# Compressed interaction network with a dense tower: three a banks and two d banks in PSUM, where there were two and three

### What is the reference?

```python
e = jnp.stack([tbl_0[ids[:, 0]], ..., tbl_31[ids[:, 31]]], axis=1)     # (1024, 32, 32)
x0 = prev = e
for W in (filter_0, filter_1):            # (32*32, 128), (32*128, 128)
    z = jnp.einsum('bhd,bmd->bhmd', x0, prev)
    b, h, m, d = z.shape
    cur = jax.nn.relu(jnp.einsum('bpd,pn->bnd', z.reshape(b, h * m, d), W))
    prev = cur
    outs.append(cur)
z = jnp.sum(jnp.concatenate(outs, axis=1), axis=-1)                    # (1024, 256)
h = jnp.concatenate([z, dense_ctx], axis=1)
h = jnp.maximum(h @ W_top1 + b_top1, 0.0)
h = jnp.maximum(h @ W_top2 + b_top2, 0.0)
y = h @ W_top3
```

### Which lines change?

PSUM bank counts of the two kinds are exchanged, so the a group of position n waits for the scaling of n-3 and no longer n-2, and the d group for the mix of n-2 and no longer n-3. The bank numbers are shifted, and the waits of the first groups of the run follow, as does the bank in which the second half of the first samples is transposed.

```diff
-A_BANKS, D_BANKS = 2, 3
+A_BANKS, D_BANKS = 3, 2
...
-        first_turn = (z_bank[:, :], d_bank[FIRST_BANK][:, :, :].rearrange(flat))
+        first_turn = (z_bank[:, :], a_bank[FIRST_BANK][:, :, :].rearrange(flat))
...
         def a_no(t, at):
-            return group_no(t, at) % A_BANKS
+            return (group_no(t, at) + FIRST_BANK) % A_BANKS
 
         def d_no(t, at):
-            return (group_no(t, at) + FIRST_BANK) % D_BANKS
+            return group_no(t, at) % D_BANKS
...
                     wait(pe, a_scaled, n + 1 - A_BANKS)
                     if n == 0:
                         pe.wait_ge(turned_out, 2)
+                        pe.wait_ge(z_ready, CHUNKS + 1)
                     if n == 1:
-                        pe.wait_ge(z_ready, CHUNKS + 2)
+                        pe.wait_ge(z_ready, CHUNKS + 3)
                     group(a_bank[a_no(t, at)], j, 2 * HG * g, t % 2).then_inc(a_done, 1)
                     wait(pe, d_added, n + 1 - D_BANKS)
-                    if n == 2:
-                        pe.wait_ge(z_ready, CHUNKS + 3)
                     group(d_bank[d_no(t, at)], j, 2 * HG * g + HG, t % 2).then_inc(d_done, 1)
```

### What did one profiled run look like?

How to read it: one execution, slowest core, us unless ns; L and a number is a source line. 1 busy time by engine, 2 the same in 40 slices (tenths; PEclk the granted TensorE clock), 3 DMA queues, 4 the chain that set the end, 5 groups by cost and what they waited for, 6 DMA issues and landing times.

```text
span 1677.8 us, 29352 instructions
## 1 busy us (share of the span) xinstructions
PE 1636.2 (98%) x7213; PEld 1344.1 (80%) x7213; DVE 1541.6 (92%) x4891; ACT 1425.2 (85%) x4733; POOL 1475.7 (88%) x1158
## 2 busy tenths in 40 slices
PE   0999999999999999999999999999999999999999
PEld 0888888888888888888888888888888888888876
DVE  1899999999999999999999999999999999999995
ACT  4888888888888898888988888888888889889895
POOL 7899899998999989999899989999899997877873
PEclk9999999999999999999999999999999999999999
DMA  3322222212221222221322222222222122132100
GB/s 78 82 75 70 61 90 71 73 58 66 95 62 59 76 74 69 75 72 49 100 70 59 69 62 90 72 74 59 70 89 63 59 74 77 60 98 68 47 2 1
DMA packets 77992, 113.99 MB, mean 68 GB/s; under 512 B 11641, under 2 KB 28569, under 8 KB 77818
## 3 DMA queue, kind: packets, MB, share of 16 engines
q1 hardware_dynamic: 69626, 107.89, 19.4%
q0 software_dynamic: 8192, 4.21, 2.8%
HBM read 93.57 MB, written 6.30 MB: 60 GB/s over the span
## 4 chain that ended last, share of the span: by engine, by line
PE 96%; POOL 2%; issue 1%; ACT 1%; DVE 0%; DMA 0%; DVEq 0%
PE a_bank L974 14%; PE d_bank L974 14%; PE a_bank L975 14%; PE a_bank L976 14%; PE d_bank L976 14%; PE d_bank L975 14%; PE l_bank L957 3%; PE l_bank L959 3%; PE l_bank L958 3%; POOL landing L400 2%; PE l_bank L965 1%; DVE mixed L820 0%; PE z_bank L1074 0%; ACT scaled L541 0%; PE x_bank L916 0%
## 5 line engine op out<-in xcount | busy, mean ns | idle before, releaser
L541 ACT ACTIVATE scaled<-a_bank,e_ring 128x128 f32<-128x128 f32 x4096 | 1177.1, 393 | 205.6 <-PE a_bank L976 199.3
L820 DVE SCALAR_TENSOR_TENSOR mixed<-d_bank,e_ring,scaled 128x128 f32<-128x128 f32 x4096 | 1130.4, 340 | 77.9 <-ACT scaled L541 62.4
L404 POOL TENSOR_TENSOR pair<-mixed 128x512 f32<-128x512 f32 x512 | 659.6, 1304 | 105.4 <-DVE mixed L820 90.6
L974 PE MATMUL a_bank<-w1h,p_hi 128*128 128x512 f32 x1024 | 402.8, 393 | 0.6 <-ACT scaled L541 0.3
L974 PE MATMUL d_bank<-w1h,p_hi 128*128 128x512 f32 x1024 | 399.5, 390 | 0.0
L975 PE MATMUL a_bank<-w1l,p_hi 128*128 128x512 f32 x1024 | 399.4, 390 | 0.0
L976 PE MATMUL a_bank<-w1h,p_lo 128*128 128x512 f32 x1024 | 399.3, 390 | 0.0
L976 PE MATMUL d_bank<-w1h,p_lo 128*128 128x512 f32 x1024 | 399.1, 390 | 0.0
L975 PE MATMUL d_bank<-w1l,p_hi 128*128 128x512 f32 x1024 | 398.9, 390 | 0.0
L404 POOL TENSOR_TENSOR a_sum<-pair 128x512 f32<-128x512 f32 x256 | 332.4, 1298 | 20.1
L400 POOL DMA_INDIRECT landing<-in_tbl,ids_all x256 | 246.0, 961 | 46.9 <-issue 14.3
(11 more groups left out here) (195 smaller groups left out, 1124.7 us busy)
## 6 DMA issues: line engine op xcount, KB each, us to landing
xb<-x_rows SPq DMA_DIRECT2D x310, 256.0 KB
z_stack<-sq_hi SPq DMA_DIRECT2D x124, 64.0 KB, 7.7
landing<-in_tbl,ids_all POOLq DMA_INDIRECT x256, 4.9
x_rows<-x_t SPq DMA_DIRECT2D x32, 128.0 KB, 2.1
x_four<-x_rows SPq DMA_DIRECT2D x16, 256.0 KB
z_stack<-sq_lo SPq DMA_DIRECT2D x62, 64.0 KB, 2.8
x_rows<-x_t SPq DMA_DIRECT2D x32, 64.0 KB, 2.0
landing<-in_wt SPq DMA_DIRECT2D x1, 512.0 KB, 6.4
```

What stands on the lines that cost most here:

```text
L404: nc.gpsimd.tensor_tensor(out_, in0, in1, ALU.add).then_inc(pool_summed, 1)
L541: last = nc.scalar.activation(scaled[:, at % (2 * HALF), h * N:(h + 1) * N], a_bank[a_no(t, at)][:, h, :], ACT.Copy, scale=e_ring[:, t % ( ...
L820: last = nc.vector.scalar_tensor_tensor(out=mixed[:, slot, cols], in0=d_bank[d_no(t, at)][:, h, :], scalar=e_ring[:, t % (2 * TPB), field: ...
L974: nc.tensor.matmul(o, p_hi[:, par, cols], hi, start=True, stop=False)
```

### How fast was the old version?

| | before |
|---|---|
| time, median of 3 | 1679.71 us |
| the profiled execution | 1679.61 us, span 1677.8 us |
| TensorE matmul busy | 1636.2 us (98%) |
| TensorE weight load busy | 1344.1 us (80%) |
| VectorE busy | 1541.6 us (92%) |
| ScalarE busy | 1425.2 us (85%) |
| GpSimd busy | 1475.7 us (88%) |

### What did the forecast say?

The prediction took TensorE to bound the loop over the 64 tiles. A loss of 1.0 us at 63 boundaries, 63 us, less about 4 us of a waits, added 59 to 1679.7: about 1739 us, range 1715 to 1762.

### Faster or slower?

Change in run time: +5.0%.

The kernel with three a banks and two d banks took 1762.44 us (median of 4 runs, 1762.29 to 1764.88) against 1679.72 us before: ratio 1.0495, interval 1.0482 to 1.0507, so 82.7 us slower. The forecast was 1739 us, range 1715 to 1762: the direction was right, the forecast loss of 59 us 29% too small. The profiled execution was the slowest of the four, 1764.88 us, with a span of 1763.1 us.

The account below looks back on a forecast made before the run.

Parts of the forecast that it names:

- Over each tile boundary VectorE's mixes from position 12 to 2, with other vector work between them, hold up the d group of position 4 by 1.0 us: At each tile boundary: VectorE's mixes take 10.3 us, TensorE's eight groups 10.9; position 4's d group waits 1.0 us with hand-over.
- Behind that d group the rest of the tile is TensorE's own pace: After position 4's d group: TensorE alone sets the rest of the tile, so the 1.0 us delay isn't won back.
- The third a bank returns 4 us of waits for a free a bank: Weight loads ahead of a groups idled 4.9 us in the run; about 4 us of that was subtracted from the loss.
- 63 equal boundaries: Over the loop's 64 tiles: the same 1.0 us lost at each of 63 tile boundaries, 63 us.
- the other side: Faster case: third a bank lets ScalarE and VectorE run earlier, a waits vanish, no d wait replaces them; 1674 us, chance 0.05.

### Why the direction was right and the size wrong

**The cause.** The whole loss of 82.7 us comes from the d bank that was taken away. With two a banks and two d banks, and one bank unused in the loop, the kernel was 82.9 us slower than the original (1763.86 against 1680.99 us), as slow as with three a banks. TensorE may start a d group only when VectorE has mixed the group two positions back; the trace shows it starting 0.05 us after that mix ended (mix 873.25, matmul 873.30), and weight loads ahead of d groups idling 142.0 us for VectorE instead of 1.1.

**"Over each tile boundary VectorE's mixes from position 12 to 2, with other vector work between them, hold up the d group of position 4 by 1.0 us": right.** VectorE took 10.3 us for these mixes, as before (862.94 to 873.25), and TensorE took 11.84 us for the eight positions from the d group of 12 to that of 4, where it took 10.88: 0.96 us. That most of this comes from work between the mixes, and from its place, was tested. With four of VectorE's 0.68 us instructions between these mixes cut to one column, the loss fell from 82.7 to 48.7 us; with four of the same size behind position 2 cut, only to 77.9. With ScalarE's four copies in the stretch and one more instruction of VectorE's cut as well, it was 29.2 us.

**"Behind that d group the rest of the tile is TensorE's own pace": wrong, and the first part of the miss.** A d group that had to wait is followed 0.12 us later than one that had not (0.80 us to the next group's start, not 0.68), so after the last late group another 0.14 us went, and 0.04 us at position 10. A tile without extra work lost 1.15 us, not 1.0: over 63 boundaries 9 us.

**"The third a bank returns 4 us of waits for a free a bank": wrong.** These waits (4.9 us before) did vanish from the trace, but no time came back: with two a banks and two d banks the loss was 82.9 us, with three a banks 82.7.

**"63 equal boundaries": too simple.** From the tiles' periods (layer 1's last matmul of one tile to the next): plain tiles, with none of the extra work named next, went from 24.73 to about 25.89 us, but tiles in which ScalarE and VectorE also square fields for later tiles from 24.73 to 26.22, the tiles that copy the next scalars from 25.55 to 26.98, three of the last four intervals, where VectorE also splits the tower's weights, from about 24.9 (25.6 for the last) to 27.2, and the first from 21.12 to 23.95. Over the last four intervals that was 7.5 us, where 1.0 us each had been counted. It fits that extra work that three banks had absorbed was now paid for, but this was not tested by itself.

Beyond 1.15 us each these other tiles lost about 9 us. With the 9 us for all boundaries and the 4 us that did not come back, that is some 23 of the 24 us between the 59 us forecast and the 82.7 us measured; the range ended 0.4 us short.

**The reason given for the other side (VectorE trails only because ScalarE feeds it late, and a third a bank cures that): did not happen.** ScalarE's scaling can't run ahead of an a group that sits in the same TensorE queue behind a stalled d group. ScalarE's idle time for a groups rose from 199.3 to 273.4 us, and VectorE's for scaled groups from 62.4 to 122.2.

**The argument also left out how little slack a bare chain has.** By the changed kernel's trace (means over plain tiles, positions 10 and 11, where no other work lies in the chain), an a group starts, ScalarE begins 0.88 us later and takes 1.14 us, VectorE begins 0.10 us later and takes 1.13: 3.25 us to the end of the mix, and 3.3 with the 0.05 us to TensorE's next matmul. Between positions 12 and 4, where it has no layer-1 matmuls, TensorE gets from an a group to the d group that needs the bank in five groups, 3.4 us. By this estimate the bare chain fits with 0.1 us to spare, and one extra instruction of 0.6 us in it, on either engine, makes TensorE wait. This is why cutting VectorE's first pair product, after position 13, to one column returned only 5.5 us: the next mix at once waited 0.21 us for its scaled group. What makes up the last 29.2 us, this narrow chain or work that stayed in, remains open.

### What carries over to other kernels?

Count a ring of banks in time, not in number: from the matmul group that fills a bank to the moment TensorE wants it back, and set against that the full reader chain with the longest run of side instructions in it. A bank matters where side work is bunched, and a bank given to the other reader of the same in-order TensorE queue doesn't replace it. Judge the loss by the periods of every kind of tile, not of the plain one alone, and expect that removing one instruction from a chain may only uncover the next.

### What did the runs show of the hardware?

A 512-column matmul group that starts after a wait runs 0.12 us longer (0.80 us to the next start and not 0.68), at an unchanged granted clock of 1.0. The Trainium skill, page "TensorE: Matmul & The Clock Gate", section "Step-by-step: what each phase is for", says that in a stream the drain of one matmul overlaps the fill of the next, and that an isolated one can't hide it. The trace has a price for each pause, 0.12 us, but does not show whether that is the drain.

From VectorE's last record of a mix to TensorE's next matmul took 0.05 us (871.62 to 871.67, 873.25 to 873.30), half of the 0.1 us that was estimated for this hand-over. VectorE's product took 0.16 us on one column where it took 0.69 us on 512.
